# Three decay buffers, the block operand built by chunks, and a ScalarE cast in the mixing stage of a vision tower

**Profiler page.** One profiled execution on the slowest core, in us unless ns is written; L12 is line 12 of the kernel. 1 busy time (PEld: TensorE's weight loads), 2 busy tenths in 40 slices (PEclk: granted clock), 3 DMA queues, 4 the chain that ended last, 5 costly groups with the idle time before them and its releaser, 6 DMA issues. The chain is left out here.

```text
span 1968.5 us, 37765 instructions
## 1 busy us (share of the span) xinstructions
PE 1665.2 (85%) x11654; PEld 1444.0 (73%) x11654; DVE 1350.6 (69%) x3606; ACT 847.0 (43%) x2165; POOL 451.3 (23%) x611
## 2 busy tenths in 40 slices
PE   5888856999994799998998998989995369996998
PEld 3556646999993677867867867867774358886998
DVE  4774565666663778878878778788763557764787
ACT  2233325444441656647537547556551343331111
POOL 1221023343332211201202202202000335552343
PEclk8887856999997888998989989989986569998999
DMA  5540122332312110211211201201103223332222
GB/s 170 193 153 6 61 86 88 115 97 93 123 47 50 35 41 25 44 30 32 48 26 32 52 22 33 55 15 40 41 15 105 74 74 112 109 90 58 65 72 59
DMA packets 122925, 132.04 MB, mean 67 GB/s; under 512 B 56484, under 2 KB 103680, under 8 KB 121660
## 3 DMA queue, kind: packets, MB, share of 16 engines
q1 hardware_dynamic: 88516, 59.11, 10.9%
q0 software_dynamic: 23168, 51.22, 9.1%
q10 hardware_dynamic: 11170, 20.85, 3.1%
HBM read 81.75 MB, written 40.18 MB: 62 GB/s over the span
## 5 line engine op out<-in xcount | busy, mean ns | idle before, releaser
L1771 DVE SCALAR_TENSOR_TENSOR mx_xs<-mx_padded,mx_taps,mx_xs 128x228 f32<-128x228 f32 x594 | 233.6, 452 | 21.4 <-ACT mx_xs L1620 18.7
L1273 PE MATMUL x_ps_up<-x_rowsT_hi,x_up_hi 128*128 128x256 f32 (+1 forms) x668 | 195.4, 293 | 10.3 <-issue 5.4
L1273 PE MATMUL x_ps_up<-x_rowsT_lo,x_up_hi 128*128 128x256 f32 (+1 forms) x668 | 190.7, 286 | 0.0
L1273 PE MATMUL x_ps_up<-x_rowsT_hi,x_up_lo 128*128 128x256 f32 (+1 forms) x668 | 190.3, 285 | 0.0
L1961 PE MATMUL mx_ps_out<-w_out,mx_zs 128*114 128x256 f32 x704 | 175.9, 393 | 3.8 <-DVE mx_zs L1845 3.8
L1952 PE MATMUL mx_ps_fm<-mx_att_block,mx_vals 114*64 114x114 f32 x1408 | 166.1, 391 | 10.7 <-DVE mx_vals L1831 10.2
L1961 PEld LDWEIGHTS mx_ps_out<-w_out,mx_zs 128*114 128x114 f32 x704 | 119.5, 180 | 56.3 <-issue 27.9
L1284 PE MATMUL x_ps_down<-x_down_hi,x_inner_hi 128*128 128x256 f32 (+1 forms) x518 | 153.3, 296 | 4.5 <-DVE x_inner_lo L1227 2.8
L1557 POOL TENSOR_TENSOR mx_mark<-mx_mark 1x1 f32<-1x1 f32 x11 | 2.4, 214 | 658.2 <-DVE mx_index L1667 577.2
L1646 ACT ACTIVATE mx_y<-mx_zs 128x456 f32<-128x456 f32 x88 | 50.2, 581 | 233.0 <-DVE mx_zs L1845 233.0
L1186 ACT ACTIVATE x_act_out<-x_ps_up,x_up_bias 128x256 f32<-128x256 f32 x184 | 87.7, 477 | 144.4 <-PE x_ps_up L1273 144.4
(11 more groups left out here) (340 smaller groups left out, 4851.4 us busy)
## 6 DMA issues: line engine op xcount, KB each, us to landing
expert_rows<-x_result SPq DMA_DIRECT2D x48, 256.0 KB, 2.3
expert_rows<-tk_zeros ACTq DMA_DIRECT2D x9, 1024.0 KB
mx_att_block<-mx_att SPq DMA_DIRECT2D x198, 45.1 KB
tk_patches<-in_patches SPq DMA_DIRECT2D x22, 342.0 KB
x_up_raw<-in_w_in POOLq DMA_DIRECT2D x7, 1024.0 KB
x_down_raw<-in_w_out POOLq DMA_DIRECT2D x7, 1024.0 KB
normed_rows<-r_normed_half SPq DMA_DIRECT2D x22, 228.0 KB
lam_rows<-mx_level_parts SPq DMA_DIRECT2D x22, 228.0 KB
```

Source lines behind the costliest of these rows:

```text
L1273: ins = pe.matmul(out, wt[p][:, u, k, m * 128:m * 128 + w], xt[:, k, :], start=(k == 0 and c == 0), stop=(k == KE - 1 and c == 2))
L1771: v.scalar_tensor_tensor(dst, padded[:, n % RING, :, c:c + SEQ], taps[:, n, c:c + 1], dst, ALU.mult, ALU.add).then_inc(conv_step if c < TA ...
```

**Old kernel.**

| What | Value |
|---|---|
| median of 3 runs | 1972.32 us (1967.32 to 1973.48) |
| the profiled execution | 1970.26 us, its span 1968.5 us |
| TensorE matmul busy | 1665.2 us (85%) |
| TensorE weight load busy | 1444.0 us (73%) |
| VectorE busy | 1350.6 us (69%) |
| ScalarE busy | 847.0 us (43%) |
| GpSimd busy | 451.3 us (23%) |
| mean granted TensorE clock | 0.886 of full speed |

**Computes.**

```python
def _L1_attn_ref(hidden_states, in_proj_w, in_proj_b, conv_w, dt_bias, A_log, L, D, norm_w, out_proj_w, out_proj_b):
    # H, HEADDIM, HIDDEN, DSTATE = 32, 64, 256, 128
    zxbcdtdl = hidden_states @ in_proj_w.T + in_proj_b
    ...
    xBC = sum((xp[:, i:i + T, :] * conv_w[:, i] for i in range(K)))
    xBC = jax.nn.silu(xBC)
    x = xBC[..., :DIM].reshape(B, T, H, HEADDIM)
    ...
    dt = jax.nn.softplus(dt + dt_bias)
    v = x * dt[..., None]
    g = -jnp.exp(A_log)[None, None, :] * dt
    lam = jax.nn.softplus(L[None, None] * dl)
    gc = jnp.cumsum(g, axis=1).transpose(0, 2, 1)
    ...
    decay = jnp.exp(diff)
    lam_ts = jnp.take_along_axis(lam.transpose(0, 2, 1, 3), lvl[None, None], axis=3)
    qk = jnp.einsum('btgn,bsgn->bgts', Cm, Bm)
    att = qk * decay * lam_ts
    y = jnp.einsum('bhts,bshp->bthp', att, v) + D_res
    yz = y * jax.nn.silu(z)
    y = yz * jax.lax.rsqrt(jnp.mean(yz * yz, axis=-1, keepdims=True) + EPS) * norm_w
    return y @ out_proj_w.T + out_proj_b
```

**Modification.** It gives `decay` a third buffer, so that the exponential of chunk n waits for `att` of chunk n - 3. ScalarE builds `att_block` in five parts, one for each chunk (`block_part`), the first two between the last exponentials; before, it built it in two parts after the last chunk. ScalarE casts the next pair's transposed rows to the high half after the second exponential, and VectorE makes the low half after `qk`; before, VectorE did both, ahead of `qk`. TensorE's `project_dtl` stands behind the decay matmuls of chunk 2. VectorE makes the first two `vals` and then runs `dtl_begin`. The kernel runs the same matmuls and the same elementwise work as before, except for the block operand, whose six ScalarE instructions of 304 columns become fifteen of 128 or 96.

```diff
--- before.py
+++ after.py
@@ -1335,6 +1335,7 @@
             return space.sem(f"mx_{what}")

         RING = 4
+        SLOTS_OF_DECAY = 3
         LATE = 2
         LATE_GROUP = (Z_TILES - LATE) // 2

@@ -1388,7 +1389,7 @@

         att = sb("att", [R, GROUPS, SEQ, 2 * GROUP])
         att_block = sb("att_block", [R, 2, SPT, SEQ, 2 * GROUP])
-        decay = sb("decay", [R, 2, CHUNK * BOTH])
+        decay = sb("decay", [R, SLOTS_OF_DECAY, CHUNK * BOTH])
         qk_all = sb("qk_all", [R, 2, R])
         qk = sb("qk", [R, SEQ, 2])

@@ -1432,6 +1433,7 @@
         moments_ready = sem("moments_ready")
         normed_ready = sem("normed_ready")
         turned_ready = sem("turned_ready")
+        normedT_high = sem("normedT_high")
         normedT_ready = sem("normedT_ready")
         dtl_ready = sem("dtl_ready")
         dtl_read = sem("dtl_read")
@@ -1601,6 +1603,18 @@
                 act.wait_ge(grown_ready, i + 1)
                 act.activation(logd[:, :, :], grown[:, :, :], ACT.Ln, bias=one[:, :]).then_inc(logd_ready, 1)

+            def front_turned(i):
+
+                act.wait_ge(turned_ready, i + 1)
+                act.copy(normedT_hi[:, :, :], ps_turned[:, 0:SS].rearrange("p (k r) -> p k r", k=KE)).then_inc(normedT_high, 1)
+
+            def block_part(i, n):
+                a, b = CHUNKS[n]
+                act.wait_ge(att_ready, DC * i + n + 3)
+                for c in range(SPT):
+                    ins = act.activation(att_block[:, 0:2, c, a:b, :], att[:, 0:2, a:b, :], ACT.Copy, scale=seq_of[:, c * SEQ:c * SEQ + 1])
+                ins.then_inc(block_by_act, 1)
+
             def turn(i, last):

                 act.activation(table[:, :], one[0:1, :], ACT.Silu)
@@ -1627,15 +1641,16 @@
                 for n in range(DC):
                     cols = (CHUNKS[n][1] - CHUNKS[n][0]) * BOTH
                     act.wait_ge(decay_ps_ready, DC * i + n + 1)
-                    if n >= 2:
-
-                        act.wait_ge(att_ready, DC * i + n + 1)
-                    act.activation(decay[:, n % 2, 0:cols], ps_decays[n % 2][0:R, 0:cols], ACT.Exp).then_inc(decay_ready, 1)
-                act.wait_ge(att_ready, DC * (i + 1) + 2)
-                for g in range(2):
-                    for b in range(SPT):
-                        ins = act.activation(att_block[:, g, b], att[:, g], ACT.Copy, scale=seq_of[:, b * SEQ:b * SEQ + 1])
-                    ins.then_inc(block_by_act, 1)
+                    if n >= SLOTS_OF_DECAY:
+
+                        act.wait_ge(att_ready, DC * i + n - SLOTS_OF_DECAY + 3)
+                    act.activation(decay[:, n % SLOTS_OF_DECAY, 0:cols], ps_decays[n % 2][0:R, 0:cols], ACT.Exp).then_inc(decay_ready, 1)
+                    if n >= SLOTS_OF_DECAY:
+                        block_part(i, n - SLOTS_OF_DECAY)
+                    if n == 1 and not last:
+                        front_turned(i + 1)
+                for n in range(DC - SLOTS_OF_DECAY, DC):
+                    block_part(i, n)
                 for n in range(CONV_TILES - LATE, CONV_TILES):
                     silu(n)
                 if not last:
@@ -1652,6 +1667,7 @@
             act.wait_ge(padded_zero, 1)
             act.wait_ge(ones_ready, 3)
             act.wait_ge(first_bias_ready, 1)
+            front_turned(0)
             grow(0)
             log_grown(0)
             with act.Fori(0, PAIRS - 1) as i:
@@ -1689,9 +1705,8 @@

             def front_turned(i):

-                v.wait_ge(turned_ready, i + 1)
+                v.wait_ge(normedT_high, i + 1)
                 src = ps_turned[:, 0:SS].rearrange("p (k r) -> p k r", k=KE)
-                step(v.tensor_copy(normedT_hi[:, :, :], src))
                 v.tensor_tensor(normedT_lo[:, :, :], src, normedT_hi[:, :, :].bitcast(F32), ALU.subtract).then_inc(normedT_ready, 1)

             def dtl_begin(i):
@@ -1737,7 +1752,7 @@
                                        ALU.mult, ALU.mult).then_inc(decay_in_ready, 1)


-            per_turn = 1 + (2 * 2 + 1) + (2 + 2 + 3 + 1) + 1
+            per_turn = 1 + 2 * 2 + (2 + 2 + 3 + 1) + 1

             def add_squares(i, k):

@@ -1787,8 +1802,6 @@
                     if n == SHARES_AFTER + 6 and not last:
                         assert next(root, True)
                         front_normed(i + 1)
-                if not last:
-                    front_turned(i + 1)

                 v.wait_ge(qk_ps_ready, i + 1)
                 for h in range(2):
@@ -1800,11 +1813,13 @@

                 def weigh(n):
                     a, b = CHUNKS[n]
-                    now = decay[:, n % 2, 0:(b - a) * BOTH].rearrange("p (t h) -> p t h", h=HEADS)
+                    now = decay[:, n % SLOTS_OF_DECAY, 0:(b - a) * BOTH].rearrange("p (t h) -> p t h", h=HEADS)
                     v.wait_ge(decay_ready, DC * i + n + 3)
                     v.tensor_tensor(now, now, qk[:, a:b, :].rearrange("p t c -> p (t c)").unsqueeze(2).broadcast_to([R, 2 * (b - a), HEADS]),
                                     ALU.mult).then_inc(weighed_ready, 1)

+                if not last:
+                    front_turned(i + 1)
                 v.wait_ge(qk_ready, i + 1)
                 weigh(0)
                 for n in range(DC):
@@ -1815,10 +1830,8 @@
                     v.wait_ge(weighed_ready, DC * i + n + 1)
                     v.wait_ge(level_ps_ready, DC * i + n + 1)
                     v.tensor_tensor(att[:, :, a:b, :].rearrange("p g t (c j) -> p (t c) g j", c=2),
-                                    decay[:, n % 2, 0:cols].rearrange("p (t g j) -> p t g j", g=GROUPS, j=GROUP),
+                                    decay[:, n % SLOTS_OF_DECAY, 0:cols].rearrange("p (t g j) -> p t g j", g=GROUPS, j=GROUP),
                                     ps_levels[n % 2][0:R, 0:cols].rearrange("p (t g j) -> p t g j", g=GROUPS, j=GROUP), ALU.mult).then_inc(att_ready, 1)
-                if not last:
-                    dtl_begin(i + 1)
                 v.wait_ge(dt_copied, i + 1)

                 for g in range(GROUPS + 1):
@@ -1831,6 +1844,8 @@
                         v.tensor_tensor(vals[:, g % 2], [ps_decay, ps_level][g % 2][0:R, :].rearrange("p (c h d) -> p c h d", c=2, h=GROUP),
                                         dt_now[:, :, g * GROUP:(g + 1) * GROUP].unsqueeze(3).broadcast_to([R, 2, GROUP, HD]),
                                         ALU.mult).then_inc(vals_ready, 1)
+                    if g == 1 and not last:
+                        dtl_begin(i + 1)
                     if g >= 1:
                         k = g - 1
                         v.wait_ge(y_ps_ready, GROUPS * i + k + 1)
@@ -1941,7 +1956,7 @@
             def heads(i, g):
                 pe.wait_ge(vals_ready, GROUPS * i + g + 1)
                 if g < 2:
-                    pe.wait_ge(block_by_act, 2 * i + g + 1)
+                    pe.wait_ge(block_by_act, DC * (i + 1))
                 else:
                     pe.wait_ge(block_ready[g % 2], 16 * SPT * ((GROUPS // 2 - 1) * i + g // 2))
                 if g >= 2:
@@ -2015,6 +2030,8 @@
                         ins = pe.matmul(out, minus[:, :], level_parts[:, :, p, LEVELS * HEADS:].unsqueeze(1).broadcast_to([R, b - a, 2, HEADS]),
                                         start=False, stop=(p == 1))
                     ins.then_inc(decay_ps_ready, 1)
+                    if n == 2 and not last:
+                        project_dtl(i + 1)
                     pe.wait_ge(att_ready, DC * i + n + 1)
                     for m in range(a // 2, b // 2):
                         ins = pe.matmul(ps_levels[n % 2][0:R, (2 * m - a) * BOTH:(2 * m - a + 2) * BOTH], level_of[:, m, :],
@@ -2025,8 +2042,6 @@
                         front(i + 1)
                     if n == 1:
                         query_keys(i)
-                        if not last:
-                            project_dtl(i + 1)
                 for g in range(GROUPS + 2):
                     if g < GROUPS:
                         turn_x(i, g)
```

**Effect.** Faster: a run takes 0.94% less time than it did.

| What | Before | After |
|---|---|---|
| median of the runs | 1969.06 us (1964.53 to 1973.48, 5 runs) | 1950.85 us (1950.18 to 1955.19, 5 runs) |
| ratio after to before, 95% interval | | 0.9906 (0.9888 to 0.9924) |
| span of the profiled execution | 1968.5 us | 1949.0 us |

The account below looks back on a forecast made before the run. VectorE's serial chain between last convolution tap and first head matmul was taken as the bound; 2.2 us a turn, about 24 us less perhaps 2, plus 3 for the clock: 1972 - 22 - 3 = 1947 us, range 1938 to 1959.

Parts of the forecast that it names:

- a chain on VectorE: Between last convolution tap and first head matmul, VectorE's `qk`, `weigh`, `att`, `vals` set the pace; 2.2 us a turn saved.
- the cast: Attention stage: the 0.63 us cast to the high half goes to idle ScalarE, counted as 0.4 us a turn.
- the waits on exponentials: Attention stage: VectorE waits 2.1 us for exponentials; the third buffer removes about half, 1.0 us a turn.
- the softplus steps moved behind `vals`: Between last `att` and first `vals`: two softplus instructions, 1.3 us, move behind `vals`, counted as 0.8 us a turn.
- the clock: Around the first heads, 4.1 us at granted clock 0.50: shorter waits save 0.2 to 0.3 us a turn, 3 us in all.
- The step that failed: Before the heads: building the block operand by chunks keeps ScalarE ready for the earlier `vals`; no size of its own.
- the way to a slower kernel: ScalarE's fifteen block instructions and cast delay exponentials and group stage: 0.3 us a turn lost, 1975 us; chance of slower 0.03.

**Why the prediction held, and where its steps missed.**

The forecast was 1947 us, 25 us less than the first median of before, from a chain on VectorE: 0.4 us a turn for the cast, 1.0 us for the waits on exponentials, 0.8 us for the softplus steps moved behind `vals`, and 3 us in all for the clock. The kernel takes 1950.85 us, 18 us less than before. Part of the agreement is luck: the forecast started from a median of 1972 us, which came out at 1969 us with two more runs, so that the time is missed by 4 us only, and the saving by 7 us. Sizes that were too high for the clock and for the softplus move also met sizes that were a little too low for the buffer and the cast.

**The main cause of the gain is the third decay buffer.** With it alone the stage from the last convolution tap to the last `att` fell from 10.38 to 9.19 us in a full turn, and the time from 1969 to 1958.89 us, 10 of the 18 us. The forecast had 1.0 us for it and named why not all of the 2.1 us of waiting would go: the later exponentials wait for TensorE's levels and decay matmuls, 1.5 us. The trace of the changed kernel shows that chain and 1.03 us of waiting left in each full turn. This step held, its size a little low (1.19 us).

**The cast was sized rightly, 0.4 against 0.46 us a turn, but only in company.** With the cast put back on VectorE in the changed kernel the stage took 9.21 us for 8.75 us in most turns, and the time was 1958.63 us. The forecast didn't see what else the move does: it makes the low half later, and TensorE's projection for the next pair needs it. In the kernel before, with the cast moved alone, TensorE stood 1.60 us in front of that projection, 0.96 us before, and the time rose by 15 us, to 1984.48 us. In the changed kernel, with the projection put back ahead of chunk 2's decay matmuls, the time was 1969.44 us in the median of ten runs, no gain at all. The buffer alone and the softplus move alone pay with the old order; but once the cast is moved, the old order costs as much as all the parts together bring. The forecast didn't mention the order.

**The step that failed is the block operand.** The forecast said that building it by chunks keeps ScalarE ready for the earlier `vals`, and counted 0.8 us a turn for the moved softplus steps. The first head matmul came 0.27 us sooner. The move by itself is worth 0.67 us, measured with it alone (from 2.18 to 1.51 us after the last `att`; 1960.33 us). The chunks take 0.40 us back. Fifteen instructions of 128 or 96 columns take 0.98 + 3.53 = 4.51 us, six of 304 columns 2.74 us, and twelve of the fifteen stand behind the last exponential, so that the operand is whole 1.77 us after the last `att`; and since each part holds both groups, the first heads wait for all of it. With two large parts, one for each group and all after the last `att`, the whole operand came later, but the first group's part sooner, and the heads started at 1.51 us. Which share of the 0.40 us is the small instructions' and which the wait for both groups isn't shown: the kernel with the large parts changed both. Of what was written down as the way to a slower kernel, one half happened at a smaller size, the block operand holding the group stage; the other did not, as the later exponentials did come earlier.

An estimate splits the two durations into a fixed part and a part by columns: twelve small ones of 120 columns on average take 0.294 us each, six large ones of 304 columns 0.457 us each, which is 0.19 us for an instruction and 0.89 ns for a column; nine more instructions are then 1.7 us. Both splits have the same 1824 columns in all, so this restates the 4.51 - 2.74 = 1.77 us of difference and is no second proof of it. The Trainium skill, in "VectorE: DVE Perf Modes", section "The TRN2 errata — SBUF-src ops pay a fixed extra latency per instruction", says of VectorE and ScalarE that a single large tile pays that latency once and many small tiles pay it per tile. The ScalarE rows here agree that there is a fixed part, 0.19 us by this estimate; what it is made of no run here shows.

**The clock gave nothing that can be seen in the sum.** The forecast took 3 us for shorter slow stretches. The stretch of 4.1 us around the first heads stood at 0.50 in all eleven turns; now it stands at 0.50 in five and at 0.52 to 0.66 in six, and yet the group stages took 34.25 us for 34.22 us. A likely reason, which no run parts from others, is that TensorE still waits there, for the block operand instead of `vals`. The attention stage's own clock did rise, from 0.79 to 0.92 over the full turns before to 0.92 to 1.00 now. It gave little: before, the stage took the same 10.37 us in turns at 0.81 and at 0.92, as VectorE sets the pace there; only the two turns at 0.79 and 0.80 were longer, by 0.2 us each.

The sum by what was measured: 1.19 us for the buffer, 0.46 us for the cast with its order and 0.67 us for the softplus steps, less 0.40 us for the small block instructions and 0.10 us in the convolution stage, which is 27.60 us long instead of 27.50 us, are 1.82 us a full turn; the mean over all eleven turns, the last of which has neither cast nor softplus steps to move, is 1.66 us, and 11 of them are the 18.2 us. What lengthens the convolution stage wasn't found: about 27.60 us show only where the cast on ScalarE and the chunks are together, not with either alone.

**What to carry to other kernels.**

When one chain hands small steps round three engines, a buffer more pays exactly the wait that the next dependence doesn't take over: follow the chain once more with the buffer in place before sizing it. Moving an instruction to an idle engine delays its result as well; look for who waits for that result in a program order, and move that wait too. Cutting an operation into pieces to start it early helps only if the piece that is needed first is ready sooner, with the fixed time of each instruction counted: here two large parts behind the last chunk, one for each group, beat five small ones begun ahead of it that each held both groups, although these were complete sooner.

**What the hardware showed that was not expected.**

With the cast alone moved, one wait of TensorE grew from 0.96 to 1.60 us, inside a stage that already had others, and the kernel was 15 us slower, though where the clock stayed up the stage was only 0.12 us longer. The wait was 1.60 us in all ten full turns. In eight turns the granted clock then went to its lower level, 1.2 instead of 2.4 GHz, within the stage (in the turn shown 0.75 over the first 6.0 us, then 0.50), in two it stayed at 1.00 through the same stretch, and the stage took about 12.1 us or 10.50 us accordingly. The same program showed both. The Trainium skill, in "TensorE: Matmul & The Clock Gate", part 1, describes a gate that halves the array's clock by how busy the array has lately been; that the clock falls behind the wait fits it, but what decides between the two kinds of turn, whose waits are alike, isn't shown here. The runs spread with the clock: with the cast moved and the projection put back the kernel took between 1958 us, at a mean granted clock of 0.896, and 1977 us, at 0.882.
